# Moving the normalisation and transposes between two stages of a software pipeline, with a new order of the queues

### Which function is being tuned?

```python
# layer 0
q_norm, c_norm = rmsnorm(query, g_q), rmsnorm(context, g_c)
Q, K, V = heads(q_norm @ Wq), heads(c_norm @ Wk), heads(c_norm @ Wv)      # 16 heads
attn = softmax(where(mask, Q @ K.T * hd ** -0.5, -inf))
x2 = rmsnorm(query + (attn @ V).reshape(B, Tq, dm) @ Wo, g_out)
# layer 1, with Q = x2 and the raw context as keys and values
Qh, Kh, Vh = heads(x2 @ W_q), heads(ctx @ W_k), heads(ctx @ W_v)          # 8 heads
X = x2 + (softmax(Qh @ Kh.T / sqrt(16)) @ Vh).reshape(b, lq, 128) @ W_o
out = relu(X @ w1.T + b1) @ w2.T + b2 + X
```

### What was edited?

The normalisation, transposes and copies of x2 leave the end of stage a and become the beginning of stage b, so for each tile they are done one step later, in the banks and semaphore counts of stage b. On PE the four transposes are now among the score matmuls of stage a, and `query1` follows them; the last units of a step are `ffn_out`, where they were maxima and transposes. On all engines the order of the units within a step is new (only the ends and the beginnings are shown). The keys, the values and the blocks of the next batch's image are loaded by separate transfers, issued at the end of the last use by the old batch, rather than at the head of the new batch's step. The amount of arithmetic is the same.

```diff
--- before.py
+++ after.py
-PE_A = Steps(order_scores() + nums("y{}", SUB) + nums("x2t{}", SUB))
+PE_A = Steps(order_scores() + nums("y{}", SUB))
 ACT_A = Steps(nums("er{}", 4) + [n for g in range(G0) for n in nums(f"e{g}" + "{}", 4)]
-              + nums("oh{}", G0) + nums("sqy{}", SUB)
-              + [n for s in range(SUB) for n in (f"xf{s}", f"x2h{s}")])
+              + nums("oh{}", G0) + nums("sqy{}", SUB))
 DVE_A = Steps(nums("o{}", G0) + ["dt", "dg", "rc"] + "rb0 on0 rb1 on1 rb2 on2 rb3 on3".split()
-              + "y0 y1 ms0 y2 ms1 x2_0 y3 ms2 x2_1 x2l0 ms3 x2_2 x2l1 x2_3 x2l2 x2l3".split())
-POOL_A = Steps(nums("ol{}", G0) + nums("ry{}", SUB))
-
-PE_B = Steps(["q"] + nums("m{}", 16) + ["mt"]
+              + nums("y{}", SUB))
+POOL_A = Steps(nums("ol{}", G0))
+
+PE_B = Steps(nums("x2t{}", SUB) + ["q"] + nums("m{}", 16) + ["mt"]
              + [n for g in range(G1) for n in [f"r{g}"] + nums(f"s{g}" + "{}", 4) + [f"v{g}"]]
              + nums("xo{}", C) + nums("h{}", C) + nums("f{}", C))
-ACT_B = Steps(["qh", "negm"] + [n for g in range(G1) for n in [f"er{g}"] + nums(f"e{g}" + "{}", 4)]
+ACT_B = Steps([n for s in range(SUB) for n in (f"xf{s}", f"x2h{s}")] + ["qh", "negm"] + [n for g in range(G1) for n in [f"er{g}"] + nums(f"e{g}" + "{}", 4)]
               + ["oh"] + nums("xh{}", C) + nums("h{}", C))
-DVE_B = Steps(["ql"] + nums("mx{}", 16) + ["od0", "rc0", "on0", "od1", "rc1", "on1", "ot", "ol"]
+DVE_B = Steps("ms0 ms1 x2_0 ms2 x2_1 x2l0 ms3 x2_2 x2l1 x2_3 x2l2 x2l3".split() + ["ql"] + nums("mx{}", 16) + ["od0", "rc0", "on0", "od1", "rc1", "on1", "ot", "ol"]
               + ["xo0", "xo1", "xl0", "xo2", "xl1", "xo3", "xl2", "xl3"]
               + [n for f in range(C) for n in (f"hh{f}", f"hl{f}")] + nums("f{}", C))
-POOL_B = Steps(nums("xb{}", C))
+POOL_B = Steps(nums("ry{}", SUB) + nums("xb{}", C))
...
+            def load_keys0(a):
+                sp.dma_start(img0[:, K0_BLK:K0_BLK + K0_ST].bitcast(F32),
+                             image0[bass.ds(batch_of(a) * P, P), K0_BLK // 2:(K0_BLK + K0_ST) // 2]).then_inc(keys0_in, 16)
+
+            def load_values0(a):
+                sp.dma_start(img0[:, K0_BLK + K0_ST:].bitcast(F32),
+                             image0[bass.ds(batch_of(a) * P, P), (K0_BLK + K0_ST) // 2:]).then_inc(values0_in, 16)
+
+            last_of = []
+
+            def next_image1(b_):
+
+                if "b" in last_of:
+                    sp.wait_ge(pe_b, PE_B.upto(b_, "v1"))
+                    load_image1(b_ + 1)
...
+            def next_keys0(a):
+
+                if "a" in last_of:
+                    sp.wait_ge(pe_a, PE_A.upto(a, "s33"))
+                    load_keys0(a + 1)
+
+            def next_values0(a):
+
+                if "a" in last_of:
+                    sp.wait_ge(pe_a, PE_A.upto(a, "v3"))
+                    load_values0(a + 1)
...
+            load_blocks0(0)
+            load_keys0(0)
+            load_values0(0)
+            load_image1(0)
...
-                if b_ is not None:
-                    q1_hi(b_)
                 if a is not None:
                     for n in range(4):
                         exps_rest(a, n)
                     for n in range(4):
                         exps(a, 0, n)
+                if b_ is not None:
+                    for n in range(2):
+                        x2_evac(b_, n)
+                if a is not None:
+                    for n in range(3):
+                        exps(a, 1, n)
+                if b_ is not None:
+                    for n in range(2, 4):
+                        x2_evac(b_, n)
+                if a is not None:
+                    exps(a, 1, 3)
+                if f is not None:
                     for n in range(4):
-                        exps(a, 1, n)
+                        x_hi(f, n)
+                if b_ is not None:
+                    q1_hi(b_)
+                if a is not None:
...
-                    q_hi(f, 3)
-                if a is not None:
-                    for n in range(2):
-                        x2_evac(a, n)
-                if f is not None:
                     neg_max(f)
-                if a is not None:
-                    for n in range(2, 4):
-                        x2_evac(a, n)
...
             def step(f, a, b_):
+                if b_ is not None:
+                    for n in range(2):
+                        mean_y(b_, n)
                 if f is not None:
                     mean_x(f)
                 if b_ is not None:
+                    norm_y(b_, 0)
+                    mean_y(b_, 2)
+                    norm_y(b_, 1)
+                    x2_lo(b_, 0)
+                    mean_y(b_, 3)
+                    norm_y(b_, 2)
+                    x2_lo(b_, 1)
+                    norm_y(b_, 3)
+                if f is not None:
+                    for n in range(2):
+                        x_normed(f, n)
+                if b_ is not None:
+                    for n in range(2, 4):
+                        x2_lo(b_, n)
+                if f is not None:
+                    for n in range(2, 4):
+                        x_normed(f, n)
+                if a is not None:
+                    o_evac(a, 0)
+                if b_ is not None:
                     q1_lo(b_)
-                    for n in range(9):
...
-                if a is not None:
-                    x2_lo(a, 0)
-                    mean_y(a, 3)
-                    norm_y(a, 2)
-                    x2_lo(a, 1)
-                    norm_y(a, 3)
-                    for n in range(2, 4):
-                        x2_lo(a, n)
 
...
             def step(f, a, b_):
+                if a is not None:
+                    for n in range(4):
+                        scores_rest(a, n)
+                    for n in range(2):
+                        scores(a, 0, n)
+                if b_ is not None:
+                    x2_transpose(b_, 0)
+                if a is not None:
+                    for n in range(2, 4):
+                        scores(a, 0, n)
+                if f is not None:
+                    x_spread(f)
+                if a is not None:
+                    scores(a, 1, 0)
+                if b_ is not None:
+                    x2_transpose(b_, 1)
+                if a is not None:
+                    scores(a, 1, 1)
+                    values(a, 0)
+                    scores(a, 1, 2)
+                if b_ is not None:
+                    x2_transpose(b_, 2)
+                if a is not None:
+                    scores(a, 1, 3)
+                if b_ is not None:
+                    x2_transpose(b_, 3)
+                if a is not None:
+                    denominators(a, 0)
+                    for n in range(2):
+                        scores(a, 2, n)
                 if b_ is not None:
                     for n in range(4):
                         query1(b_, n)
...
-                if f is not None:
-                    max_unit(f, 29)
-                if a is not None:
-                    x2_transpose(a, 0)
+                    for n in range(2, 4):
+                        ffn_out(b_, 1, n)
                 if f is not None:
                     for n in range(30, 32):
                         max_unit(f, n)
-                if a is not None:
-                    x2_transpose(a, 1)
+                if b_ is not None:
+                    for n in range(2):
+                        ffn_out(b_, 2, n)
                 if f is not None:
                     max_transpose(f)
-                if a is not None:
+                if b_ is not None:
                     for n in range(2, 4):
-                        x2_transpose(a, n)
+                        ffn_out(b_, 2, n)
+                    for n in range(4):
+                        ffn_out(b_, 3, n)
```

More of the change, by code:

```diff
@@ L507, in step @@
                 if b_ is not None:
+                    next_image1(b_)
+                if f is not None:
+                    next_blocks0(f)
+                if b_ is not None:
+                    store(b_, 0)
+                if a is not None:
+                    next_values0(a)
+                if b_ is not None:
+                    store(b_, 1)
+                if f is not None:
+                    stack_max0(f)
+                if b_ is not None:
                     for n in range(2, 4):
                         store(b_, n)
-                if f is not None:
[L511 to L515, removed]
             load_rows(0)
             load_columns(0)
-            step_new(0, None, None, "f")
-            step_new(1, 0, None, "a")
-            step_new(2, 1, 0, "b")
+            load_blocks0(0)
+            load_keys0(0)
+            load_values0(0)
+            load_image1(0)
+            step(0, None, None)
+            step(1, 0, None)
+            step(2, 1, 0)
             with sp.Fori(0, (NT - 4) // TPB) as k:
@@ L524, in _ @@
                     i = TPB * k + (n + 1)
[L525 to L528, removed]
```

(243 more changed lines are left out.)

298 lines of the change are left out of this document (83 added, 215 removed).

### What did one profiled run look like?

How to read it: one execution, slowest core, us unless ns; L and a number is a source line. 1 busy time by engine, 2 the same in 40 slices (tenths; PEclk the granted TensorE clock), 3 DMA queues, 4 the chain that set the end, 5 groups by cost and what they waited for, 6 DMA issues and landing times.

```text
span 1642.9 us, 26815 instructions
## 1 busy us (share of the span) xinstructions
PE 1435.8 (87%) x8208; PEld 602.5 (37%) x8208; DVE 1122.0 (68%) x2284; ACT 682.3 (42%) x1325; POOL 309.3 (19%) x292
## 2 busy tenths in 40 slices
PE   3444597989999999989898989899998989898977
PEld 2333132343434343434343343434342434343322
DVE  8885546766677676758676767667576768675634
ACT  2313344535353626354444545353626354443422
POOL 0001020302122212212130302122212213130301
PEclk9666798999999999999999999999999999999978
DMA  6225305040404041222304050404041222202010
GB/s 202 113 94 184 88 1 148 3 147 4 142 25 144 32 125 48 96 55 77 89 29 147 0 170 2 141 10 141 25 122 54 96 77 77 73 26 74 1 36 26
DMA packets 77564, 129.16 MB, mean 79 GB/s; under 512 B 11764, under 2 KB 44404, under 8 KB 74460
## 3 DMA queue, kind: packets, MB, share of 16 engines
q1 hardware_dynamic: 77532, 128.76, 25.1%
HBM read 52.91 MB, written 27.18 MB: 49 GB/s over the span
## 4 chain that ended last, share of the span: by engine, by line
PE 77%; issue 9%; DVE 9%; ACT 2%; DMA 1%; POOL 1%; ACTq 0%; DVEq 0%; SPq 0%; POOLq 0%
PE bank L1263 47%; PE bank L1401 4%; PE bank L1397 4%; PE bank L1385 4%; PE bank L1413 4%; PE bank L1361 4%; PE bank L1447 2%; DVE mx L1005 2%; PE bank L1484 2%; PE bank L1464 2%; PE bank L1479 2%; DVE XS L1056 1%; DVE ybuf L1050 1%; PE bank L1410 1%; PE bank L1379 1%
## 5 line engine op out<-in xcount | busy, mean ns | idle before, releaser
L1005 DVE TENSOR_REDUCE mx<-bank 128x2 f32<-128x308 f32 x512 | 228.0, 473 | 116.1 <-PE bank L1361 114.9
L1263 PE MATMUL bank<-AT,WQ 128*128 128x512 f16 x768 | 191.0, 388 | 2.9 <-POOL AT L570 2.8
L1263 PE MATMUL bank<-WO,AO 128*128 128x512 f16 x768 | 188.0, 379 | 2.3 <-POOL AO L574 2.1
L1263 PE MATMUL bank<-XS,W 128*128 128x512 f16 x768 | 185.5, 380 | 0.6 <-DVE XS L1107 0.6
L1263 PE MATMUL bank<-HS,W 128*128 128x512 f16 x768 | 182.4, 379 | 0.1
L678 ACT ACTIVATE Pr<-bank 128x512 f32<-128x512 f32 x256 | 140.5, 595 | 99.2 <-PE bank L1385 98.2
L1361 PE MATMUL bank<-img,Qs 128*128 128x308 f16 x512 | 130.4, 300 | 20.3 <-DVE mx L1005 11.3
L1070 DVE TENSOR_REDUCE mx<-bank 128x2 f32<-128x308 f32 x256 | 115.0, 476 | 47.1 <-PE bank L1447 41.5
L578 POOL TENSOR_TENSOR ry<-msy,mhalf 128x1 f32<-128x1 f32 x64 | 62.5, 976 | 396.1 <-DVE msy L1046 396.1
L570 POOL TENSOR_TENSOR AT<-xt_in,AT 128x512 f16<-128x512 f32 x64 | 73.6, 1163 | 286.9 <-ACT AT L659 286.9
L704 ACT ACTIVATE XT<-bank 128x512 f32<-128x512 f32 x64 | 38.2, 597 | 206.2 <-DVE outb L1120 184.3
(11 more groups left out here) (185 smaller groups left out, 2184.0 us busy)
## 6 DMA issues: line engine op xcount, KB each, us to landing
Qst<-Qs SPq DMA_DIRECT2D x192, 128.0 KB, 2.5
xin<-x SPq DMA_DIRECT2D x16, 1024.0 KB, 5.2
xt_in<-xt SPq DMA_DIRECT2D x16, 1024.0 KB, 7.2
xres<-xin SPq DMA_DIRECT2D x16, 1024.0 KB, 4.6
out<-outb SPq DMA_DIRECT2D x64, 256.0 KB, 2.1
image<-img SPq DMA_DIRECT2D x4, 1656.0 KB, 5.4
Q1st<-Q1s SPq DMA_DIRECT2D x192, 32.0 KB, 1.8
img<-image SPq DMA_DIRECT2D x4, 1040.0 KB, 5.1
```

What stands on the lines that cost most here:

```text
L1005: dve.tensor_reduce(mx[:, s, 4 * m + 2 * half:4 * m + 2 * half + 2], ring_f[bank_f(f"m{n}")][:, 0:UNIT].rearrange("p (h k) -> p h k", h=2) ...
L1263: ins = pe.matmul(dst, lhs(p, c), rhs(q, c), start=c == 0 and n == 0, stop=c == chunks - 1 and n == len(PASSES) - 1)
```

### How fast was the old version?

| | |
|---|---|
| median of 3 runs | 1644.88 us (1642.98 to 1645.67) |
| profiled execution | 1644.63 us, span 1642.9 us |
| PE busy | 1435.8 us (87%), weight loads 602.5 us |
| DVE / ACT / POOL busy | 1122.0 (68%) / 682.3 (42%) / 309.3 us (19%) |
| chain that ended last | PE 77%, issue 9%, DVE 9%, ACT 2%, DMA 1%, POOL 1% |
| mean granted TensorE clock | 0.941 |
| DMA | 129.16 MB, mean 79 GB/s |

### Did it help?

Change in run time: -2.5%.

The kernel after takes 1603.25 us, median of 4 runs (1600.73 to 1606.88). The kernel before, run beside it, takes 1644.03 us (1642.98 to 1645.67). The ratio is 0.9751, with a 95% interval of 0.9739 to 0.9763: 40.8 us less. The profiled execution has a span of 1600.8 us, 42.1 us under the span of before.

The account below looks back on a forecast made before the run. TensorE was taken as the bound in the steady loop. Savings of 1.7 us idle plus 0.7 us clock made 2.4 us a step, 36 us over 15 steps; forecast 1610 us, 8 times in 10 between 1580 and 1640.

Parts of the forecast that it names:

- small cost of 0.5 us a step: In each step: allowance of 0.5 us for the new order of maxima and less time for row maxima to reach the scores.
- The idle per step: TensorE, mostly at the seam between two steps: idle falls from 4.4 to about 2.7 us a step.
- 3.3 us of waits that go: Seam: TensorE's waits for x2's low part (1.9 us) and the scaled rows (1.4 us) a step are removed.
- 2.5 us of new idle: Among the scores: about 2 us because ScalarE holds up the transposes, plus 0.5 us for maxima order and row maxima.
- ScalarE's: Before the third group's second score: twelve exps and eight x2 copies, 11.9 us against some 10 us of TensorE work.
- The clock: Matmuls after the seam, query1: lower clock costs up to 1.7 us; about half goes, 0.7 us a step.
- The image loads: Loads of the next batch's image issued earlier: give little, as TensorE shows no long wait for them.
- 3 us on the last step: Last step, where stage b runs alone: the whole x2 chain is bare, costing some 3 us.

### Why was the prediction right, and which terms were off?

**What the gain is.** The kernel became 40.8 us faster (1644.03 to 1603.25 us) because TensorE no longer stands still at the seam between two steps. The serial chain that makes x2 (scale on VectorE, transpose on TensorE, copies on ScalarE, low part on VectorE) could not copy anything before the output of stage b of the previous tile was done, since the first copy overwrites `XT`, which that output still reads. In the kernel before (start us, us):

```profile
968.01 0.69 DVE L1120 SCALAR_TENSOR_TENSOR outb<-bank,XT 128x512 f32<-128x512 f32 x1 [0.77 <-PE bank L1263]
968.82 0.60 ACT L704 ACTIVATE XT<-bank 128x512 f32<-128x512 f32 x1 [12.43 <-DVE outb L1120]
974.47 0.69 DVE L1056 TENSOR_TENSOR XS<-bank,XS 128x512 f16<-128x512 f32 x1 [0.57 <-ACT XS L705]
```

The last `ffn_out` ended at 967.81 us and the first matmul of query1, which TensorE had to do before any score, began at 975.22 us. Now the scores of the next tile run beside this chain. Over the 13 full steps TensorE's idle time fell from 4.55 to 1.64 us a step. A full step went from 86.70 us, without clock loss, to 83.33 us, and ten of the 13 lost 1.5 to 1.7 us of clock loss as well.

**The move and the order are one change.** The prediction treated the new order as a small cost of 0.5 us a step, beside a move that brings the gain by itself. That step failed. With the new order and the early loads but x2 at the old place the kernel took 1756.88 us; with x2 moved and the early loads but the old order elsewhere it took 1764.48 us; both are over 110 us slower than the kernel before, and only together do they give 1603.25 us. In the kernel before, the last maxima and their transpose fell into the seam between the parts of the chain; the new order takes them out, and with x2 left at its place one idle stretch there grew to 2.71 us where the longest but the last had been 0.77 us; that seam is only 0.5 us longer, 7.9 us from `ffn_out` to query1 instead of 7.4, but holds less work, and the matmuls behind it run longer at the lower clock. Moving the scores to the head of the step makes them need the row maxima there, and if these are finished last, the first scores wait for their DMA, 3.54 us in the step read. The kernel after finishes the maxima early, so that 18 matmuls of the last `ffn_out`, 4.05 us, cover the copy and the transfer. (These two kernels were laid out by hand and not tuned, so their times say what each half does in such an order, not the best that it could do.)

**The idle per step: right direction, half the size.** The forecast was 4.4 us falling to about 2.7 us, a gain of 1.7 us; measured over the 13 steps it fell from 4.55 to 1.64 us, a gain of 2.9 us. The forecast's sum does not close: it named 3.3 us of waits that go and 2.5 us of new idle, which would leave 3.6 us, and took away the other 1.1 us without a reason. In this it was lucky: the waits for the last maxima (8.1 us in 13 steps) and those behind query1 (4.5 and 2.1 us) are gone from the list of the kernel after as well. The term that was mis-sized is ScalarE's. The prediction multiplied 20 exps and copies by their mean duration of about 0.6 us, 11.9 us, against 10 us of TensorE work, and expected 2 us of idle. The timeline of ScalarE in the kernel after (same columns as that of TensorE) shows them closer together:

```profile
949.25 2.19 ACT L698 ACTIVATE Pr<-bank 128x512 f32<-128x512 f32 x4 [1.20 <-PE bank L1402]
951.43 2.25 ACT L690 ACTIVATE Pr<-bank 128x512 f32<-128x512 f32 x4
953.57 0.60 ACT L716 ACTIVATE XT<-bank 128x512 f32<-128x512 f32 x1
954.04 0.62 ACT L717 ACTIVATE XS<-bank 128x512 f16<-128x512 f32 x1
...
959.08 0.61 ACT L690 ACTIVATE Pr<-bank 128x512 f32<-128x512 f32 x1
```

Each lasts about 0.6 us, but the copies start 0.47 us after one another, and four exps take 2.19 us. The 20 operations fit in 959.69 - 949.25 = 10.4 us. TensorE was busy 10.0 us of the 11.08 us from 949.00 to 960.08, so the estimate of its work was good, and the idle there was 1.1 us and not 2. The Trainium skill says so beforehand: in "ScalarE: Activation LUTs", section "Step-by-step: what each stage is for", back-to-back ACTIVATEs overlap by about 93 ns. By this trace it is about 70 ns for the exps ((2.19 - 0.60) / 3 = 0.53 us from start to start) and about 130 ns for the copies.

**The clock: right, and it carries more than it seemed.** The forecast allowed 0.7 us a step. Ten of the 13 steps of before ran query1 at the lower of the two levels, 1.2 GHz, and took 88.17 to 88.40 us, the other three 86.70 us: 16.3 us over 13 steps, 1.25 us a step. In the kernel after TensorE's busy time is 5.3 us over that of the common step, 0.4 us a step, all at the three changes of batch; so 0.8 us a step went. (The last 0.3 us of the 4.07 us a step are busy time at the full clock, 82.14 us in a step before and 81.82 us after; why is not shown.) The two kernels with half of the change show what more idle brings: with idle of 7.5 and 7.9 us a step, TensorE needs 87.8 and 87.5 us of busy time for work that takes 81.8 us at the full clock. Some 3 us more idle than in the longer steps of before thus went with about 4 us more of low clock. Two seams of before with the same waits ended differently, 4.46 us for query1 in one and 2.78 us in the other. The Trainium skill, "TensorE: Matmul & The Clock Gate", section "What's actually happening", says that the window in which activity is measured is free-running; these two seams agree with it, and no run here tests it.

**The image loads: judged on the wrong kernel.** The prediction gave the early loads little, since TensorE had no long wait for them before. There query1 and the seam covered them. In the new order the scores that need the keys open the step. With the loads put back at the head of the step the kernel took 1629.92 us, 26.7 us more, with waits of 6.0 us for keys and 3.0 us for blocks at each of three changes of batch. So most of the gain needs the early loads, too: without them 14.4 us of it were left. One of them still costs: with the load of the blocks issued behind the stores and the row maxima's transfer the kernel took 1598.21 us, and the three longer steps were gone.

**What was given back: foreseen at the wrong end.** The forecast put 3 us on the last step, where stage b is alone; it lost 1.44 us. The fill of the pipeline lost 8.9 us. In the step that has only stages f and a, TensorE now has nothing behind the row maxima, and waits for the copies of the queries and for the maxima:

```profile
266.08 1.01 PE L1391 MATMUL bank<-ident,mx 128*16 128x128 f32 x4 [0.66 <-DVE mx L1010]
274.76 1.05 PE L1402 MATMUL bank<-Qst,img 97*32 97x512 f16 x8 [7.67 <-DMA Qst<-Qs]
```

Before, the transposes of x2 and query1 stood in that place, and the scores began at 274.65 us. They begin at 274.76 us in the kernel after, which still has this work before it. That the fill's loss comes from there is read from the traces; no run undid it. So there is luck in the number: the forecast of 1610 us came out 6.8 us from the time because its errors offset each other, 52.9 us (13 steps of 4.07 us) instead of 36 us (15 steps of 2.4 us) saved in the steps, and 10.8 us instead of 3 us lost at the ends.

### What carries over to other kernels?

When one engine is the bound and idles only at the seam of a software pipeline, ask which buffer ties the chain there, and move the chain one stage on, under work that does not need it. Then ask what the work that now stands first in the step needs (row maxima, a DMA, the next batch's keys), and finish that some microseconds before the end of the step; without this the move made the kernel 7% slower here. Price a queue of short operations by the distance of their starts and not by their durations, and price a seam by the matmuls behind it as well.

### What was not expected of the hardware?

- A wait of 1.09 us at a seam, with 0.48 us more right after it, was followed by matmuls at the lower clock: the granted clock was 0.63 from 444 to 452 us, and the step took 86.74 us. Without the wait, and with the same 0.49 us after it, it took 83.32 us, and the granted clock of the step was 1.00. Waits of 0.91 and 0.73 us at the other two changes of batch went with steps of 85.44 and 84.98 us.
- Idle and its price in clock are not in proportion. Two steps of the kernel before with the same 4.6 us of idle had 2.0 us of extra busy time (83.84 against 81.8 us) and 0.3 us (82.14 us in a step of 86.70 us); steps with 7.5 to 7.9 us of idle, in the two kernels with half of the change, had 5.7 to 6.0 us.
